# Graph network kernel: both products of an attention layer in one chunked pass, the twin search with an input from PSUM, and the adding transfers placed anew

### Which function is being tuned?

```python
def _gatv2_layer(x, src, dst, Wl, bl, Wr, br, att, bias, heads, out_ch, concat):
    N = x.shape[0]
    xl = (x @ Wl + bl).reshape(N, heads, out_ch)
    xr = (x @ Wr + br).reshape(N, heads, out_ch)
    e = jax.nn.leaky_relu(xl[src] + xr[dst], NEG_SLOPE)
    logits = jnp.einsum('ehc,hc->eh', e, att)
    m = jax.ops.segment_max(logits, dst, num_segments=N)
    ex = jnp.exp(logits - m[dst])
    denom = jax.ops.segment_sum(ex, dst, num_segments=N)
    msg = xl[src] * (ex / denom[dst])[..., None]
    out = jax.ops.segment_sum(msg, dst, num_segments=N)
    return out + bias
...
h = _gatv2_layer(h, src, dst, Wl1, bl1, Wr1, br1, att1, bias1, heads=8, out_ch=16, concat=True)
h = jax.nn.elu(h)
h = _gatv2_layer(h, src, dst, Wl2, bl2, Wr2, br2, att2, bias2, heads=1, out_ch=64, concat=False)
h = jax.nn.elu(h)
...
out = segment_sum(norm[:, None] * xw[row], col)   # the next layer, norm from edge weights
```

### Which lines change?

A new function `two_dense` computes XR and XL of a layer in one pass in chunks of four blocks: one turned input feeds both products. In layer 2 its first stages also take over the blend, bias and elu of layer 1 chunk by chunk. In the logits pass the group's weights are no longer broadcast by DMA: one row is loaded, and a TensorE matmul with a row of ones spreads it over a PSUM bank, from which the first twin operation reads; the mask of the second lies in PSUM too. The banks of `lcol` and `lrow` are shared for that. `put_aside` runs inside the pass once the twins are done, and four groups are merged in the pass's tail; the other counts change from (6, 54, 10), 6, (4, 60, 10) to (4, 2, 58, 12), (4, 4, 54, 12).

```diff
--- before.py
+++ after.py
@@ -61,8 +61,7 @@
 UNIT_LIST = [(c, f) for c in range(DENSE) for f in range(NB // FILL)]
 FIRST = (12, 0, 0)
 ONES_FROM = 160
-MERGES = ((6, 54, 10), (4, 60, 10))
-BETWEEN = 6
+MERGES = ((4, 2, 58, 12), (4, 4, 54, 12))
 assert FAR % 2 == 0
...
@@ -776,6 +777,173 @@
             S.end_stage()
             begin()
+        def two_dense(name, H, C, K, XL, XR, tab, rstd=None, blend=None):
+            W = H * C
+            room = B2.rearrange("p b d -> p (b d)")
...
+            with ExitStack() as ps:
+                tp = [psum(ps, f"tp{i}", [P, CB * P]) for i in range(2)]
+                right = [psum(ps, f"right{i}", [P, CB, P]) for i in range(2)]
+                left = [psum(ps, f"left{i}", [P, CB, P]) for i in range(2)]
+                for eng in (ve, ac):
+                    wait(eng, chain[0].sem, chain[0].n)
...
+                def store(c):
+                    sp.wait_ge(S("moved"), 2 * c + 2)
+                    settle(sp, "sync")
+                    sp.dma_start(tab.rearrange("(b p) d -> p b d", p=P)[:, chunk(c)[1], :], XL[:, chunk(c)[1], :]
+                                 ).then_inc(S("stored"), 16)
+                def stage(c):
+                    wait(ve, S("turned"), c - 1)
+                    at = chunk(c)[1]
+                    ve.scalar_tensor_tensor(by_block(T[c % 2], c, K), B0[:, at, :], 0.0, tall(rstd[:, at], K), ALU.max,
+                                            ALU.mult).then_inc(S("staged"), 1)
+                def mix(c):
+                    acc, c_e, c_s, heads_before, width = blend
+                    at = chunk(c)[1]
+                    each = lambda s: s[:, at, :].unsqueeze(3).broadcast_to([P, chunk(c)[0], heads_before, width])
+                    by_head = lambda a: a.rearrange("p b (h c) -> p b h c", h=heads_before)
+                    m, o = by_block(MIX[c % 2], c, K), by_block(OTHER[c % 2], c, K)
+                    wait(ve, S("bent"), 2 * (c - 1))
+                    ve.tensor_tensor(by_head(m), by_head(acc[:, at, 0:K]), each(c_e), ALU.mult).then_inc(S("mixing"), 1)
+                    ve.tensor_tensor(by_head(o), by_head(B0[:, at, :]), each(c_s), ALU.mult).then_inc(S("mixing"), 1)
+                    ve.wait_ge(S("mixing"), 3 * c + 2)
+                    ve.tensor_tensor(m, m, o, ALU.add).then_inc(S("mixing"), 1)
+                    ve.wait_ge(S("mixing"), 3 * c + 3)
+                    ve.tensor_tensor(m, m, wide(bias[:, 0:K], chunk(c)[0]), ALU.add).then_inc(S("mixed"), 1)
+                def bend(c):
+                    cols = chunk(c)[0] * K
+                    ac.wait_ge(S("mixed"), c + 1)
+                    wait(ac, S("staged"), c - 1)
+                    ac.activation(EXP[c % 2][:, 0:cols], MIX[c % 2][:, 0:cols], ACT.Exp).then_inc(S("bent"), 1)
+                    ac.activation(POS[c % 2][:, 0:cols], MIX[c % 2][:, 0:cols], ACT.Relu).then_inc(S("bent"), 1)
+                def join(c):
+                    cols = chunk(c)[0] * K
+                    ve.wait_ge(S("bent"), 2 * c + 2)
+                    wait(ve, S("turned"), c - 1)
+                    ve.scalar_tensor_tensor(T[c % 2][:, 0:cols], EXP[c % 2][:, 0:cols], 1.0, POS[c % 2][:, 0:cols], ALU.min,
+                                            ALU.add).then_inc(S("staged"), 1)
+                def turn(c):
+                    pe.wait_ge(S("staged"), c + 1)
+                    wait(pe, S("copied"), c - 1)
+                    for j in range(chunk(c)[0]):
+                        m = pe.transpose(tp[c % 2][0:K, j * P:(j + 1) * P], by_block(T[c % 2], c, K)[:, j, :], ident[:, :])
+                    m.then_inc(S("turned"), 1)
+                def copy(c):
+                    cols = chunk(c)[0] * P
+                    ac.wait_ge(S("turned"), c + 1)
+                    wait(ac, S("product"), c - 1)
+                    ac.activation(XT[0:K, c % 2, 0:cols], tp[c % 2][0:K, 0:cols], ACT.Copy,
+                                  bias=-1.0 if blend else 0.0).then_inc(S("copied"), 1)
+                def multiply(c):
+                    pe.wait_ge(S("copied"), c + 1)
+                    wait(pe, S("moved"), 2 * (c - 1))
+                    for to, by in ((right, wmat), (left, wmat_l)):
+                        for j in range(chunk(c)[0]):
+                            m = pe.matmul(to[c % 2][:, j, 0:W], XT[0:K, c % 2, j * P:(j + 1) * P], by[0:K, 0:W],
+                                          start=True, stop=True)
+                    m.then_inc(S("product"), 1)
+                def move(c):
+                    blocks, at = chunk(c)
+                    ve.wait_ge(S("product"), c + 1)
+                    ve.tensor_tensor(XL[:, at, :], left[c % 2][:, 0:blocks, 0:W], wide(wbias_l[:, 0:W], blocks), ALU.add
+                                     ).then_inc(S("moved"), 1)
+                    ve.tensor_tensor(XR[:, at, :], right[c % 2][:, 0:blocks, 0:W], wide(wbias[:, 0:W], blocks), ALU.add
+                                     ).then_inc(S("moved"), 1)
...
+                def on_vector():
+                    late = 3 if blend else 2
+                    for s in range(CHUNKS + late):
+                        if s < CHUNKS:
+                            (mix if blend else stage)(s)
+                        if blend and 0 <= s - 1 < CHUNKS:
+                            join(s - 1)
+                        if s == late:
+                            ve.wait_ge(S("weights"), 64)
+                        if s >= late:
+                            move(s - late)
+                    attention()
+                    ve.wait_ge(S("moved"), 2 * CHUNKS)
+                def on_scalar():
+                    for s in range(CHUNKS + 1):
+                        if blend and s < CHUNKS:
+                            bend(s)
+                        if s:
+                            copy(s - 1)
+                def on_tensor():
+                    pe.wait_ge(S("weights"), 64)
+                    for s in range(CHUNKS + 1):
+                        if s < CHUNKS:
+                            turn(s)
+                        if s:
+                            multiply(s - 1)
...
+                on_vector()
+                on_scalar()
+                on_tensor()
+                for c in range(CHUNKS):
+                    store(c)
+                sp.wait_ge(S("stored"), 16 * CHUNKS)
+            S.end_stage()
         def meanwhile(row, width, steps):
@@ -1495,7 +1663,8 @@
             Z = area[0:W, 0:3 * GT, :].rearrange("p (r t) e -> p r (t e)", r=3)
             LOC = area[:, 3 * GT:6 * GT, :].rearrange("p b e -> p (b e)").bitcast(BF16).rearrange(
                 "p (r t e) -> p r t e", r=6, t=GT)
-            KW = area[:, 6 * GT:10 * GT, :].rearrange("p (r t w) d -> p r t w d", r=2, t=GT)
+            KEYS = area[:, 6 * GT:8 * GT, :].rearrange("p (r t) d -> p r t d", r=2)
+            WROW = area[0:1, 8 * GT:10 * GT, :].rearrange("p (r t) d -> p r t d", r=2)
             JUNK = area[:, 10 * GT:11 * GT + GT // 2, :].rearrange("p b d -> p (b d)").bitcast(BF16).rearrange(
                 "p (r t d) -> p r t d", r=3, t=GT)
             TH = GT * H
@@ -1521,8 +1690,10 @@
             sp.wait_ge(S("between"), 4)
             with ExitStack() as ps:
                 picked = [psum(ps, f"picked{i}", [P, GT * P]) for i in range(4)]
-                lcol = [psum(ps, f"lcol{i}", [P, 4 * P]) for i in range(2)]
-                lrow = [psum(ps, f"lrow{i}", [P, 4 * P]) for i in range(2)]
+                both = [psum(ps, f"lcol{i}", [P, 4 * P]) for i in range(2)]
+                lcol, lrow = ([b[:, i * 2 * P:(i + 1) * 2 * P] for b in both] for i in range(2))
+                later_mask = psum(ps, "later_mask", [P, GT, P])
+                wspread = psum(ps, "wspread", [P, GT, P])
                 def gather_rows(q, slot, turn):
                     gather(tab, R, W, q, lambda: wait(po, S(f"kept{q % DEEP}"), 16 * (q // DEEP)))
@@ -1577,7 +1748,8 @@
                 def weigh(q, slot, turn):
                     pe.wait_ge(S("leaky"), q + 1)
-                    wait(pe, S("logit"), q - 1)
+                    wait(pe, S("lcopied"), q - 1)
                     for j in range(GT):
                         m = pe.matmul(lcol[slot % 2][:, j * H:(j + 1) * H], Z[:, q % 3, j * P:(j + 1) * P], attT[0:W, 0:H],
                                       start=True, stop=True)
...
+                    sp.dma_start(WROW[:, n % 2], rows[:, :, 1]).then_inc(S(f"keys{n % 2}"), 16)
+                def spread_weights(q, slot, turn):
+                    if q % 2 or q // 2 >= len(own):
+                        return
+                    n = q // 2
+                    pe.wait_ge(S(f"keys{n % 2}"), 32 * (n // 2 + 1))
+                    wait(pe, S("twins"), 2 * GT * n)
+                    pe.matmul(wspread[:, :, :].rearrange("p t e -> p (t e)"), ones[0:1, :],
+                              WROW[:, n % 2].rearrange("p t e -> p (t e)"), start=True, stop=True
+                              ).then_inc(S("wspread"), 1)
```

(115 more changed lines are left out.)

### What did one profiled run look like?

One profiled execution on the slowest core, in us unless ns is written; L12 is line 12 of the kernel. 1 busy time (PEld: TensorE's weight loads), 2 busy tenths in 40 slices (PEclk: granted clock), 3 DMA queues, 4 the chain that ended last, 5 costly groups with the idle time before them and its releaser, 6 DMA issues. The chain is left out here.

```text
span 7318.3 us, 111512 instructions
## 1 busy us (share of the span) xinstructions
PE 5341.9 (73%) x30292; PEld 4378.1 (60%) x30292; DVE 3861.8 (53%) x12254; ACT 2048.4 (28%) x6378; POOL 4785.4 (65%) x4393
## 2 busy tenths in 40 slices
PE   1477878727746888887784599366666569999999
PEld 0367777616646777776674599365666535555555
DVE  5655552259964555522785444666666544434343
ACT  0233333329842222332894100122222220000000
POOL 1377777668857777776888374277777527467373
PEclk9877778859966777777996799688888789999999
DMA  4388985546623444434442487255555549999998
GB/s 166 109 290 288 297 281 161 129 93 142 140 51 91 118 121 119 113 79 70 70 76 25 173 283 263 83 159 158 158 158 157 102 145 304 305 298 304 298 305 262
DMA packets 843979, 1270.45 MB, mean 174 GB/s; under 512 B 229424, under 2 KB 561771, under 8 KB 830517
## 3 DMA queue, kind: packets, MB, share of 16 engines
q1 hardware_dynamic: 540582, 905.70, 38.5%
q0 software_dynamic: 207392, 219.55, 16.1%
q10 hardware_dynamic: 95372, 137.95, 5.3%
HBM read 1026.53 MB, written 237.38 MB: 173 GB/s over the span
## 5 line engine op out<-in xcount | busy, mean ns | idle before, releaser
L808 POOL DMA_INDIRECT ACC<-table,TABS x1760 | 1809.8, 1028 | 686.9 <-issue 682.0
L892 POOL DMA_INDIRECT adjacency<-TABS x600 | 1037.9, 1730 | 349.7 <-issue 295.3
L1113 POOL DMA_INDIRECT BUF<-table,TABS x840 | 799.1, 951 | 628.7 <-DMA table<-ACC 275.5
L808 POOL DMA_INDIRECT BUF<-table,TABS x880 | 837.8, 952 | 320.3 <-issue 320.3
L1562 PE MATMUL picked<-G,OH 128*128 128x128 f32 (+1 forms) x2352 | 628.0, 360 | 449.8 <-DVE G L1541 241.2
L1563 PE MATMUL picked<-ident,ACC 128*128 128x128 f32 (+1 forms) x3520 | 895.0, 347 | 0.0
L1562 PEld LDWEIGHTS picked<-G,OH 128*128 128x128 f32 (+1 forms) x2352 | 438.6, 221 | 527.8 <-DVE G L1541 303.7
L1864 PE MATMUL asum<-BUF 128*128 128x144 f32 x3520 | 560.4, 304 | 166.7 <-DVE BUF L1842 162.4
L1563 PEld LDWEIGHTS picked<-ident,ACC 128*128 128x128 f32 (+1 forms) x3520 | 678.2, 223 | 0.0
L1575 DVE TENSOR_TENSOR BUF<-BUF,picked 128x512 f32<-128x512 f32 (+1 forms) x440 | 298.9, 680 | 654.2 <-ACT BUF L1569 646.6
L1476 PE MATMUL sums<-BUF,OH 128*128 128x128 f32 x1760 | 317.4, 337 | 398.6 <-DVE BUF L1462 398.1
(11 more groups left out here) (345 smaller groups left out, 9813.5 us busy)
## 6 DMA issues: line engine op xcount, KB each, us to landing
TABS<-adjacency SPq DMA_DIRECT2D x272, 512.0 KB
BUF<-in_edge_pair SPq DMA_DIRECT2D x880, 128.0 KB
BUF<-adjacency SPq DMA_DIRECT2D x102, 1024.0 KB
BUF<-adjacency SPq DMA_DIRECT2D x204, 512.0 KB, 5.2
adjacency<-zeros ACTq DMA_DIRECT2D x56, 1792.0 KB
BUF<-key_and_weight SPq DMA_DIRECT2D x150, 512.0 KB
G<-adjacency SPq DMA_DIRECT2D x136, 512.0 KB
kept<-ACC SPq DMA_DIRECT2D x220, 272.0 KB
```

What stands on the lines that cost most here:

```text
L808: po.indirect_dma_start(rows[:, slot, j, 0:width], None, tab, bass.IndirectOffsetOnAxis(ap=SRC[:, q * GT + j:q * GT + j + 1], axis=0)).the ...
L892: po.indirect_dma_start(adj_flat, bass.IndirectOffsetOnAxis(ap=PLACE[:, k:k + 1], axis=0), TOTAL[:, k:k + 1], None, compute_op=ALU.add).th ...
L1113: po.indirect_dma_start(R[:, q % deep_ring, j, :], None, table, bass.IndirectOffsetOnAxis(ap=SRC[:, k:k + 1], axis=0)).then_inc(S(f"gather ...
```

### What were the times without the change?

| what | value |
|---|---|
| time, median of 3 runs | 7302.48 us (7298.83 to 7325.05) |
| profiled execution | 7320.12 us, span 7318.3 us |
| GpSimd (POOL) busy | 4785.4 us, 65% of the span |
| TensorE (PE) busy | 5341.9 us, 73% |
| VectorE (DVE) busy | 3861.8 us, 53% |
| ScalarE (ACT) busy | 2048.4 us, 28% |
| two products of layer 1 | about 225 to 290 us of the span |
| logits pass of layer 1; its last gathers | about 315 to 1477 us; 1444 us |
| sums pass of layer 1 | about 1605 to 2070 us |
| logits pass of layer 2; its last gathers | about 2215 to 3463 us; 3434 us |
| last adding transfers end | about 4036 us |
| one adding transfer (L892), 600 of them | 1730 ns mean |
| hot tile (L1541), 128x512 | 505 ns mean |

### Faster or slower?

Change in run time: -2.3%.

The changed kernel takes 7145.97 us (median of 4 runs, 7133.29 to 7151.69) against 7308.81 us before, measured beside it: a ratio of 0.9766 with a 95% interval of 0.9750 to 0.9782. The profiled execution took 7151.69 us, span 7149.8 us.

What follows compares the result with a forecast made beforehand. GpSimd's issue of 880 gathers bounds each logits pass, the new chain then setting about 11.0 us per pair. +45 - 20 - 35 - 25 + 10 = -25 us, taken as -37: 7265 us, range 7180 to 7335.

Steps and rivals of the forecast that it cites:

- The forecast's gain: Whole kernel: outside the logits passes -20, -35, -25 and +10 us; with +45 in the first pass -25, taken as -37.
- At best 75 pairs gain 0.4 and 1.0 us: Logits passes: with one twin input from PSUM, gathers shorten by at most this per pair, 105 us in all.
- A new chain of about 11.0 us per pair, so +45 and 0: Logits passes: spread, twins, hot tile and next pick set the pace; 45 us lost in the first, nothing gained in the second.
- The prediction's terms: Chain per pair: weights spread behind matmuls 2.5 us, 512-column spread 1.25, twins 2.5, hot tile 0.5, TensorE's other group 4.1.
- TensorE's own share: Chain per pair, without the 512-column spread: 2.5 us for the eight matmuls of a pick and 4.1 for the other group.
- The first pass as a whole, forecast +45: First logits pass, first to last gather: 45 us lost to the new chain per pair of groups.
- Between the layers, forecast -35: First sums to second pass: 64 adding transfers last some 130 us, the remaining 48 take 95, products fit beside them.
- 37 transfers per 100 us: Between first sums and second pass: GpSimd's rate of adding transfers in the slow stretch, against 1.9 us each beside it.
- The small terms: Outside the passes: first two products -20 us, transfers moved into the first pass's tail +10, second layer's end -25.
- The stretch with the first layer's products: Ahead of the first pass: the first two products shrink from 65 to about 45 us, -20.
- The one behind the first pass: Behind the first pass: transfers moved into its tail, behind the zero fills, cost 10 us.
- At the second layer's end: Sums already wait for transfers there; 16 moved into the second pass's tail save 25 us.

### Why the direction was right and the size wrong

**The direction.** The forecast's gain came from outside the two logits passes: -70 us there, -103 measured. For the passes themselves it had +45 us, and they gained 65; that the sum still pointed the right way rests on the other terms.

**The main cause.** The largest gain comes from GpSimd no longer waiting for VectorE. In the logits passes GpSimd sets the pace with 880 gathers each. Two kernels that differ only in where the twin operations read their second input (both spread the weights on TensorE and load the old, larger key transfers) took 7225.09 us with it in SBUF and 7173.27 us with it in PSUM: 52 us, 20 in the first pass (1185.5 and 1165.2 us) and 42 in the second (1167.0 and 1125.5 us). The same cause is worth 21 us more between the layers, as told below; that is 73 of 163 us. It is not the bytes: with the smaller key transfers of the change the second pass took 1125.0 us. It is not the spread's higher clock: that pass took 1175.5 us with both inputs in SBUF and no spread, at a clock of 0.72 in the window 2400 to 2800 us, and 1167.0 us with the spread at 0.82. The timelines of GpSimd and VectorE before the change, in a step of the second pass, show one such wait:

```profile
2419.18 0.95 POOL L808 DMA_INDIRECT ACC<-table,TABS  x1 [0.30 <-issue]
2420.43 1.78 POOL L808 DMA_INDIRECT ACC<-table,TABS  x1 [0.30 <-issue]
2422.51 0.94 POOL L808 DMA_INDIRECT ACC<-table,TABS  x1 [0.30 <-issue]
...
2420.24 0.47 DVE L1626 SCALAR_TENSOR_TENSOR BUF<-BUF,TABS,beyond 128x256 bf16<-128x256 f32 x1
2420.64 0.08 DVE L1626 DVE_READ_ACCUMULATOR BUF<-BUF,TABS,beyond 128x1 f32 x1
2420.64 0.74 DVE L1622 SCALAR_TENSOR_TENSOR BUF<-BUF,TABS 128x512 bf16<-128x512 f32 x1
```

The gather of 1.78 us starts at 2420.43 amid twin operations with two SBUF inputs; the second of those shown ends at 2420.64 + 0.74 = 2421.38, and the gather ends at 2422.21. The gather ahead started before these operations and took its usual 0.95, so this one lost 0.83 us. Longer operations show the same thing more plainly; this is GpSimd and then VectorE between the layers, before the change:

```profile
2100.11 6.41 POOL L892 DMA_INDIRECT adjacency<-TABS  x1 [0.30 <-issue]
2106.83 6.42 POOL L892 DMA_INDIRECT adjacency<-TABS  x1 [0.30 <-issue]
2113.55 6.42 POOL L892 DMA_INDIRECT adjacency<-TABS  x1 [0.30 <-issue]
2120.28 8.57 POOL L892 DMA_INDIRECT adjacency<-TABS  x1 [0.30 <-issue]
...
2098.40 6.69 DVE L1950 TENSOR_TENSOR BUF<-ACC,st 128x6272 f32<-128x6272 f32 x1
2105.13 6.69 DVE L1951 TENSOR_TENSOR BUF<-BUF,st 128x6272 f32<-128x6272 f32 x1
2111.85 6.69 DVE L1952 TENSOR_TENSOR BUF<-BUF 128x6272 f32<-128x6272 f32 x1
2118.58 6.69 DVE L1953 TENSOR_TENSOR BUF<-BUF,bias 128x6272 f32<-128x6272 f32 x1
2125.31 3.43 DVE L656 TENSOR_SCALAR BUF<-BUF 128x6272 f32<-128x6272 f32 x1
```

One transfer fits into each VectorE operation: it ends 1.4 us after the operation that ran when it started (2105.09 and 2106.52; 2111.82 and 2113.25), while a free one takes 1.55. The fourth is longer, 8.57 us: it ends at 2128.85, 0.1 us behind the TENSOR_SCALAR, which has only one input in SBUF and yet held it up as well. The Trainium skill, page "SBUF — State Buffer", section "Who interferes with whom", says that a VectorE instruction with two SBUF inputs contends with a GpSimd instruction that reads SBUF, since VectorE's second input comes through a read interface that the two share, and calls the shared ports an exclusive lock. GpSimd's waits in these rows agree with it. A wait of VectorE for GpSimd does not show in them: the operation that starts at 2105.13 runs beside the transfer that ends at 2106.52 and takes 6.69 us like the others.

**"At best 75 pairs gain 0.4 and 1.0 us": right in its cause, and then given away.** The prediction read from the number of gathers (72 or 73 per 100 us of the second pass with twins, 80 without) that operations with two SBUF inputs lengthen them, and put the most that can be had at 30 us in the first pass and 75 in the second. The second gained 63, and the prediction counted none of it.

**A new chain of about 11.0 us per pair, so +45 and 0: the step that failed.** The prediction let both logits passes go at the pace of a new chain, 11.0 us per pair of groups against 10.4 and 11.0 before, and so forecast 45 us lost in the first and nothing gained in the second; measured were 2 and 63 us gained. The chain (spread behind the pick, twins behind the spread, hot tile behind the twins, next pick behind the hot tile) is there: TensorE waits 1.22 us for the hot tile once per pair. Here is TensorE in one pair of the second pass after the change; the lines left out are alike:

```profile
2421.65 0.43 PE L1733 MATMUL picked<-G,OH 128*64 128x128 f32 x2
...
2423.54 1.12 PE L1793 MATMUL wspread<-BUF,ones 1*128 1x512 f32 x2
2424.59 1.05 PE L1754 MATMUL lcol<-attT,BUF 64*128 64x1 f32 x8
...
2427.17 0.69 PE L1733 MATMUL picked<-G,ACC 128*64 128x128 f32 x2 [1.22 <-DVE G L1712]
...
2431.58 0.38 PE L1765 MATMUL lcol<-ident,ACC 128*4 128x128 f32 x2
```

Two things went wrong. One is its length: from the first to the last spread it took 10.7 us per pair in the first pass (301.6 to 1106.1 us, 75 steps) and 10.3 in the second (2175.0 to 2925.4 us, 73 steps). The prediction's terms add up to 10.85, rounded up to 11.0, and the mis-sized one is VectorE's: the four twin operations between spread and hot tile take 1.95 us on average in both passes, not 2.5. TensorE's own share was priced at 6.6 us and takes that in the second pass: in the pair shown 1.9 us from 2421.65 to the spread at 2423.54, at a granted clock of 1.00 (the fast level), and 4.7 us from 2427.17 to the next pair at 2431.89, of which the pick up to 2430.60 takes 3.4 us at a granted clock of 0.54 (nearly all at the slow level). In the first pass it takes 7.0 us on average. The chain's length in the first pass depends on the key transfers too: with the old, larger ones it took 10.9 us per pair.

The other is its weight: the pass ends by GpSimd's gathers, and these run ahead in a ring of twelve groups. A chain that is slower per pair only uses up that lead, and TensorE makes up for it when the twins are done. By my estimate from these lengths, passes at the chain's own pace would have lost some 22 us (75 pairs at 10.7 in place of 10.4) and gained some 52 (74 pairs at 10.3 in place of 11.0). So the length is most of the miss in the second pass and half of it in the first; the other half there, 24 us, is the weight. The window behind the last twins of the first pass has 657 TensorE records beside 80 gathers; at some 52 records per pair that is 12.6 pairs picked against 10 gathered:

```profile
1100.00:1200.00 100.00, 90.34 (x657) 83.28 (x657) 34.59 (x78) 45.29 (x171) 75.91 (x80) 0.88 0.61 170
```

With the ring cut to eight groups the first pass took 20 us longer (1166.1 against 1145.8 us) and GpSimd waited 62 us for stores of kept rows in place of 33, while the chain stayed at 10.6 us per pair (10.7 with twelve). So the twelve groups take up much of the chain, not all of it: GpSimd waited 4.6 us for such stores with both inputs in SBUF and no spread.

**The first pass as a whole, forecast +45, measured -2.** Three parts nearly cancel in it, as kernels that differ by one of them show: with both inputs in SBUF the spread and VectorE's wait for it added 29 us (1156.7 to 1185.5), the inputs in PSUM took off 20 (to 1165.2), and the halved key transfers, which the prediction left out, took off 19 (to 1145.8). In the second pass the key transfers made no difference (1125.5 and 1125.0 us); the DMA engines are busy 0.83 of the time in the first pass's window and 0.43 in the second's.

**Between the layers, forecast -35, measured -57.** Sixteen transfers went elsewhere and one product fell away, as forecast. What was missed is in the rows above: of the 64 transfers five took 6.4 to 8.6 us, because the blend and elu ran as whole operations, five of them of 6.69 us with two SBUF inputs. The 64 lasted 152 us, where the prediction had 130; the 48 that remain last 94, as forecast (95). In chunks of 512 columns (0.69 us each) no transfer takes over 2.1 us, so that it waits for at most 0.5. With the blend whole again, ahead of the same chunked products, this stretch took 23 us more and the kernel 21 (7177.03 against 7156.48 us). The prediction saw 37 transfers per 100 us and took it for the pace of a slow stretch.

**The small terms.** The stretch with the first layer's products gained 24 us (forecast 20). The one behind the first pass, into whose tail four groups of transfers moved, took 4 us less in place of 10 more. At the second layer's end the wait for transfers behind the sums is gone, but 48 of them now stand beside the last elementwise work and outlast it, so that the stretch gained 14 us and not 25. This is a window after the change in which GpSimd alone is at work:

```profile
3860.00:3870.00 10.00, 0.00 (x0) 0.00 (x0) 0.00 (x0) 0.00 (x0) 7.66 (x5) 0.50 0.25 0
```

**What stays open.** With the twins as before the second pass still took 15 us less than before the change. It starts behind other work than before, and the phase between gathers and twin operations may differ; no run separates this. Nor was the chunked pass of two products put back alone, so the 24 us ahead of the first pass and what is left of the 57 us between the layers (34 us) are read from the traces of both kernels and not shown by a run. In the twin stretch of the second pass 75 gathers of the changed kernel are still over 1.0 us long (1.17 in a pair looked at, in place of 0.95), and 74 of them start just ahead of or beside the TENSOR_SCALAR that makes the hot tile, which has one input in SBUF; no run changed that operation.

### What carries over to other kernels?

Where GpSimd sets the pace with indirect DMAs, look at the lengths of its single instructions: some over their usual time can mean that they wait for VectorE operations with two inputs in SBUF, as here, and one input in PSUM, or pieces of 512 columns in place of thousands, gave most of the time back here without longer VectorE operations. Bringing the input to PSUM has a price of its own, though: the spread cost 29 us in the first pass. A new chain between two engines that do not set the pace is priced against the lead of the ring ahead of them and the time they have to catch up, not per step, and its terms from the records of the operations that are in it. A stretch with a low rate of instructions is worth a look at single instructions before its rate is used in a sum.

### What did the runs show of the hardware?

- The twin operation with one input in PSUM is as long as with both in SBUF (128x512: 739 ns against 743), and the gathers beside it take 0.97 us on average in the window 2400 to 2800 us, against 1.04 to 1.06 with both in SBUF.
- An indirect adding DMA of GpSimd that is issued during a VectorE operation of 6.69 us with two SBUF inputs takes 6.4 us in place of 1.55, and one took 8.57 us as a TENSOR_SCALAR with one SBUF input followed; the VectorE operations keep their length.
- With one 512-column matmul per two groups added on TensorE, and VectorE's wait for it, both twin inputs in SBUF, the granted clock was 0.82 in place of 0.72 in the window 2400 to 2800 us. TensorE's busy time in it rose only from 331.6 to 340.1 us of 400, though 37 such matmuls of about 1.1 us were added in it.
